# A six-sublayer decoder on one core: moved cross attention, norm, context keys and a tiled mask in the first half, moved projections, queries and bank releases in the second

## The diff under test

Nothing is computed differently, apart from the form of one matmul. In the first half:

- The causal mask is added into the scores' banks by four 64x64 by 64x512 matmuls, one for each quarter of the array, in place of two of 128x128 by 128x512.
- The context keys of group a are made in tile step 1 of the round, in pd, and kept alternately in `kq` and in `sq`; they were made in pc at the end of the round.
- The sum, statistics and norm of x1 are moved on VectorE from the end of one round into the first two steps of the next, and their root on ScalarE likewise. x1 is transposed after step 3 and not 2.
- In a tile step TensorE does the cross scores of the next tile and the attention of the tile before ahead of the cross attention. VectorE shifts the cross scores ahead of keeping the cross attention; ScalarE keeps z ahead of the exponential. The root of group b's first norm comes one step later.
- The normed rows of group b are transposed into pe and not into pa.

In the second half:

- Queries 1 and 3 and the transposes of queries 3 come one step of the keys earlier, attention 1 comes one step later.
- Three sums (x3, x4, x5) signal when their PSUM bank has been read, and the next writer waits for that and not for the statistics that follow.
- On ScalarE the latents and the values of attention 1 are kept ahead of an exponential, one root comes behind the copy of the values, and the last z is kept ahead of the square of the next group's queries.
- The output projection of tile 2 is moved to the end of the round, beside that of tile 3.

```diff
--- before.py
+++ after.py
@@ -221,7 +221,7 @@
         qg = kq[:, 0:2 * GT].rearrange("p (j n) -> p j n", n=GT)
-        kj = kq[:, 4 * GT:8 * GT].rearrange("p (j n) -> p j n", n=GT)
+        kj = [kq[:, 4 * GT:8 * GT].rearrange("p (j n) -> p j n", n=GT), sq]
         latt, cwt, tl = kq[0:R, 0:GT], kq[0:E8, GT:2 * GT], kq[:, 2 * GT:3 * GT]
@@ -300,6 +300,7 @@
...
         ones_set = sig("ones_set")
+        x3_summed, x4_summed, x5_summed = sig("x3_summed"), sig("x4_summed"), sig("x5_summed", 1, 1)
         x5_stat, x5_rstd, x5_ready, x5_turned, x5t_ready = (
@@ -321,7 +322,7 @@
         def _(sp):
             for ahead in (xb_ready, n_ready, n_turned, stat1, vx_made, r2_ready, peak_done, cn_ready, stored, yp_ready,
-                          x5_stat):
+                          x5_stat, x5_summed):
                 sp.sem_inc(ahead.sem, ahead.lead)
@@ -376,12 +377,15 @@
             def pass_a(b, a, x):
+                def context_keys():
+
+                    pe.wait_ge(c_loaded.sem, c_loaded.at(a, 16))
+                    pe.wait_ge(stat1.sem, stat1.at(a, 0))
+                    pe.matmul(pd[:, :], w("xk"), flat(c_in), start=True, stop=True).then_inc(kx_made.sem, 1)
+
                 def context():
-                    pe.wait_ge(c_loaded.sem, c_loaded.at(a, 16))
-                    pe.wait_ge(s_shifted.sem, s_shifted.at(a, TILES))
                     ctxt = flat(c_in)
-                    pe.matmul(pc[:, 512:1024], w("xk"), ctxt, start=True, stop=True).then_inc(kx_made.sem, 1)
                     for b in range(SEQ):
@@ -395,9 +399,9 @@
                 def turn_n():
                     pe.wait_ge(n_ready.sem, n_ready.at(b, 1))
-                    if a is not None:
-                        pe.wait_ge(z_kept.sem, z_kept.at(a, TILES))
-                    turn(pa[:, 512:1024], nrm, n_turned)
+                    if x is not None:
+                        pe.wait_ge(r2_ready.sem, r2_ready.at(x, 1))
+                    turn(pe_, nrm, n_turned)
                 def queries_x():
@@ -410,8 +414,6 @@
...
                               start=True, stop=True).then_inc(q_made.sem, 1)
-                    if p == 1 and x is not None:
-                        pe.wait_ge(kx_kept.sem, kx_kept.at(x, 1))
                     if p >= 2:
@@ -435,9 +437,11 @@
...
                         pe.wait_ge(s_shifted.sem, s_shifted.at(a, t))
-                    for c in range(2):
-                        pe.matmul(pc[:, 512 * c:512 * c + 512], ident16, causal_t, start=True, stop=False,
-                                  skip_group_check=True)
+                    for e in range(2):
+                        for b in range(2):
+                            r = slice(S * e, S * e + S)
+                            pe.matmul(pc[S * b:S * b + S, 512 * e:512 * e + 512], ident16[r, r], causal_t[r, :],
+                                      start=True, stop=False, skip_group_check=True)
                     for p in range(NP):
@@ -469,7 +473,7 @@
                 def project(t):
                     if t == 0:
-                        pe.wait_ge(stat1.sem, stat1.at(a, 0))
+                        pe.wait_ge(kx_kept.sem, kx_kept.at(a, 1))
                     pe.wait_ge(z_kept.sem, z_kept.at(a, t + 1))
@@ -492,7 +496,7 @@
...
                                 last = pe.matmul(pb[S * b:S * b + S, col:col + 256], qg[r, j, at:at + S],
-                                                 kj[r, :, at:at + S], start=True, stop=True)
+                                                 kj[x % 2][r, :, at:at + S], start=True, stop=True)
                     last.then_inc(sx_made.sem, 1)
                 def turn_x(t):
@@ -528,7 +532,7 @@
...
                     if x is not None:
-                        if p == 2:
+                        if p == 3:
                             turn_x1()
@@ -537,26 +541,30 @@
...
                         values(t)
+                    if a is not None and t == 1:
+                        context_keys()
                     if x is not None and t < TILES:
...
                         scores(t)
+                    if x is not None and t + 1 < TILES:
+                        scores_x(t + 1)
+                    if a is not None and 1 <= t < TILES:
+                        attend(t - 1)
                     if x is not None and t < TILES:
                         attend_x(t)
-                        if t + 1 < TILES:
-                            scores_x(t + 1)
                     if x is not None and t == TILES:
...
                         project_x()
-                    if a is not None and 1 <= t <= TILES:
+                    if a is not None and t == TILES:
                         attend(t - 1)
-                    if b is not None and t == TILES + 1:
-                        turn_n()
                     if a is not None and t >= 2:
                         project(t - 2)
+                    if b is not None and t == TILES:
+                        turn_n()
@@ -657,7 +665,7 @@
...
                     if t == 1:
-                        pe.wait_ge(x5_stat.sem, x5_stat.at(m, 0))
+                        pe.wait_ge(x5_summed.sem, x5_summed.at(m, 0))
                     if t >= 2:
@@ -781,7 +789,7 @@
                 def turn_cw():
                     pe.wait_ge(cw_ready.sem, cw_ready.at(f, 1))
-                    bank_free(x3_stat, n)
+                    bank_free(x3_summed, n)
                     for t in range(TILES):
@@ -815,23 +823,25 @@
...
+                            if p == 0:
+                                queries(m, 1)
                             if p == 1:
-                                queries(m, 1)
                                 turn_q(0)
...
                                 queries(m, 2)
-                            if p == 5:
-                                queries(m, 3)
-                            if p == 6:
-                                turn_q(2)
-                            if p == 8:
-                                turn_q(3)
                         if f is not None and c == 0:
...
                                 gate()
+                        if m is not None and c == 0:
+                            if p == 4:
+                                queries(m, 3)
+                            if p == 6:
+                                turn_q(2)
+                            if p == 7:
+                                turn_q(3)
                         if n is not None and c == 0:
@@ -860,7 +870,7 @@
...
                         else:
-                            experts(6, x4_stat)
+                            experts(6, x4_summed)
                     for i in range(1, 5):
@@ -876,7 +886,7 @@
...
                         if m is not None and c == 1 and i == 4:
-                            for t in range(TILES - 1):
+                            for t in range(TILES - 2):
                                 project_y(t)
@@ -895,6 +905,7 @@
...
                     turn_z(SEQ - 1)
+                    project_y(TILES - 2)
                     project_y(TILES - 1)
@@ -945,7 +956,7 @@
                 def keep_nt():
                     act.wait_ge(n_turned.sem, n_turned.at(b, 1))
-                    act.activation(tT[:, :], pa[:, 512:1024], ACT.Copy).then_inc(nt_ready.sem, 1)
+                    act.activation(tT[:, :], pe_[:, :], ACT.Copy).then_inc(nt_ready.sem, 1)
                 def keep_x1t():
@@ -961,7 +972,7 @@
                 def keep_kx():
...
                     for j in range(4):
-                        last = act.activation(kj[:, j, :], pc[:, 512:1024], ACT.Identity, scale=k("mask4", j, j + 1),
+                        last = act.activation(kj[a % 2][:, j, :], pd[:, :], ACT.Identity, scale=k("mask4", j, j + 1),
                                               bias=bxkm[:, j:j + 1])
@@ -986,7 +997,9 @@
...
                     if x is not None:
-                        if p == 2:
+                        if p == 1:
+                            root(x, stat1, "eps5", lnv, mv, rstd, rstd1)
+                        if p == 3:
                             keep_x1t()
@@ -995,16 +1008,18 @@
...
                         keep_px(t)
+                    if a is not None and t == 1:
+                        keep_kx()
+                    if a is not None and 1 <= t < TILES:
+                        keep_z(t - 1)
                     if a is not None and t < TILES:
                         exps(t)
-                    if b is not None and t == TILES - 1:
-                        rms_root()
                     if x is not None and t == TILES:
                         keep_zxt()
-                    if a is not None and t >= 1:
+                    if b is not None and t == TILES:
+                        rms_root()
+                    if a is not None and t == TILES:
                         keep_z(t - 1)
-                    if a is not None and t == TILES:
-                        keep_kx()
                     if x is not None and t + 1 < TILES:
@@ -1013,8 +1028,6 @@
...
```

(48 more changed lines are left out.)

## What the kernel has to compute

```python
x = layernorm(x + L0_attn(x))               # 16 heads of 64, scores masked causally, softmax over the QUERIES (axis=-2)
x = layernorm(x + L0_xattn(x, ctx, ctx))    # 16 heads of 8, keys and values from ctx
x = layernorm(x + L0_ffn(x))                # layernorm, quantised by max|xn| over everything, ternary weight
x = layernorm(x + L1_attn(x))               # latent = x @ W_basis.T, scores latent @ latent.T, causal softmax, 16 heads of 8
x = layernorm(x + L1_xattn(ctx, x, mask))   # queries from x, keys and values from [ctx, x], 16 heads of 64, RMS-normed q, k
x = layernorm(x + L1_ffn(x))                # 8 experts of 128x128, the 2 with the largest gate logits, + bias
...
def L0_attn(x):
    normed = x * rsqrt(mean(x * x, axis=-1) + EPS)
    q, k, v = split(normed @ W_qkv.T + b_qkv)
    scores = where(causal_mask, -inf, einsum('bqhd,bkhd->bhqk', q, k))
    attn = softmax(scores, axis=-2)
    z = einsum('bhqk,bkhd->bqhd', attn, v)
    return z.reshape(..., 1024) @ W_o.T + b_o
```

## Baseline

| | |
|---|---|
| time, median of 3 executions | 2904.91 us (2900.38 to 2905.92) |
| the profiled execution: its time, its span | 2897.81 us, 2895.7 us |
| TensorE matmul (PE) busy | 2502.5 us, 86% of the span |
| VectorE (DVE) busy | 1808.0 us, 62% |
| ScalarE (ACT) busy | 1344.2 us, 46% |
| GpSimd (POOL) busy | 585.9 us, 20% |
| mean granted TensorE clock | 0.963 of full speed |
| chain of work that ended last | PE 55%, DVE 27%, ACT 13%, issue 3% |

### Profiler output for the unedited kernel

The page is one execution under the profiler, slowest core; times in us unless marked ns, Lnnn a source line. Parts: engine busy times, 40 slices in busy tenths (PEclk is TensorE's granted clock), DMA queues, the critical chain, the costliest instruction groups (busy, mean ns, idle before and its releaser), DMA issues.

```text
span 2895.7 us, 74340 instructions
## 1 busy us (share of the span) xinstructions
PE 2502.5 (86%) x32496; PEld 1580.5 (55%) x32496; DVE 1808.0 (62%) x4229; ACT 1344.2 (46%) x2339; POOL 585.9 (20%) x583
## 2 busy tenths in 40 slices
PE   6989998899988873699899989989989999998995
PEld 3655565566665552365555655555555565555553
DVE  3676667776666662446666666665666666666554
ACT  2444444444444431355544555544545455555451
POOL 1132222222222321221121121121112112112010
PEclk9999999999999985699999999999999999999996
DMA  1000000000000000000000000000000000000000
GB/s 67 9 9 13 9 10 9 9 9 9 9 13 9 9 31 15 4 6 2 9 9 2 9 9 6 4 9 9 1 9 9 2 9 9 2 9 9 6 1 8
DMA packets 29218, 28.22 MB, mean 10 GB/s; under 512 B 1240, under 2 KB 26080, under 8 KB 28512
## 3 DMA queue, kind: packets, MB, share of 16 engines
q1 hardware_dynamic: 28896, 23.47, 2.7%
HBM read 19.27 MB, written 4.19 MB: 8 GB/s over the span
## 4 chain that ended last, share of the span: by engine, by line
PE 55%; DVE 27%; ACT 13%; issue 3%; POOL 0%; DMA 0%; SPq 0%; DVEq 0%; POOLq 0%; ACTq 0%
PE pa L712 5%; PE pa L764 4%; PE pe L805 4%; PE pc L732 3%; PE pa L428 3%; PE pc L685 3%; PE pb L745 3%; PE pc L417 3%; PE pc L447 3%; PE pa L411 3%; PE pb L501 2%; DVE small L1524 2%; DVE st L1588 2%; DVE small L1577 2%; PE pc L665 2%
## 5 line engine op out<-in xcount | busy, mean ns | idle before, releaser
L1332 POOL TENSOR_TENSOR sq<-kt 128x512 f32<-128x512 f32 x128 | 133.2, 1041 | 712.5 <-ACT kt L1085 565.3
L712 PE MATMUL pa<-wts,vblk 128*128 128x512 f32 x512 | 247.2, 605 | 22.5 <-ACT va L1100 22.5
L1252 POOL TENSOR_TENSOR va<-va,small 128x1024 f32<-128x1024 f32 x64 | 121.7, 1902 | 641.6 <-DVE small L1415 641.6
L1606 DVE TENSOR_TENSOR st<-pc,small 128x1024 f32<-128x1024 f32 x128 | 156.2, 1221 | 101.6 <-PE pc L732 87.8
L1661 DVE SCALAR_TENSOR_TENSOR y<-pe,small,y 128x128 f32<-128x128 f32 x448 | 157.1, 351 | 92.6 <-PE pe L805 79.0
L1106 ACT ACTIVATE st<-st,small 128x1024 f32<-128x1024 f32 x128 | 146.8, 1147 | 122.8 <-DVE st L1606 122.8
L805 PE MATMUL pe<-wts,tx 128*128 128x512 f32 x256 | 149.4, 667 | 44.4 <-ACT kq L1043 21.7
L712 PEld LDWEIGHTS pa<-wts,vblk 128*128 128x128 f32 x512 | 90.6, 189 | 146.3 <-issue 96.7
L1100 ACT ACTIVATE va<-pa 128x1024 f32<-128x1024 f32 x128 | 130.2, 1017 | 84.8 <-PE pa L712 84.6
L732 PEld LDWEIGHTS pc<-qt,kt 64*64 64x64 f32 x8192 | 131.1, 134 | 70.3 <-issue 57.9
L938 ACT ACTIVATE st<-st 128x1024 f32<-128x1024 f32 x64 | 67.6, 1057 | 217.0 <-DVE st L1407 217.0
(11 more groups left out here) (232 smaller groups left out, 5413.3 us busy)
## 6 DMA issues: line engine op xcount, KB each, us to landing
x_in<-x SPq DMA_DIRECT2D x16, 256.0 KB, 2.8
c_in<-ctx_t SPq DMA_DIRECT2D x16, 256.0 KB, 2.7
c_in<-ctx SPq DMA_DIRECT2D x16, 256.0 KB, 3.1
out<-zx SPq DMA_DIRECT2D x16, 256.0 KB, 2.4
wts<-weights_a SPq DMA_DIRECT2D x2, 1024.0 KB, 9.2
wts<-weights_b SPq DMA_DIRECT2D x1, 2048.0 KB
wts<-weights_a SPq DMA_DIRECT2D x1, 969.0 KB
wts<-weights_b SPq DMA_DIRECT2D x1, 807.5 KB
```

What stands on the lines that cost most here:

```text
L712: last = pe.matmul(pa[:, 512 * h:512 * h + 512], kvt[:, b, :], w("yv", 512 * h, 512 * h + 512), start=True, stop=True)
L1606: dve.tensor_tensor(st[:, b % 2, :].rearrange("p (e a n) -> p e a n", e=2, n=S), pc[:, :].rearrange("p (e a n) -> p e a n", e=2, n=S), by_ ...
```

## Forecast, written ahead of the run

The prediction took TensorE to set the pace. It summed 52 us from the first half and 70 from the second to 122, expected about a fifth back, leaving about 100 us: 2805 us, range 2750 to 2858.

## On the chip

New time over old: 0.9465, so faster.

The changed kernel took 2747.49 us (median; 2746.32 to 2748.38), against 2902.64 us of the kernel before, timed beside it. The ratio is 0.9465 with a 95% interval of 0.9449 to 0.9482: faster by 155 us, or 5.3%.

The account below looks back on a forecast made before the run.

Parts of the forecast that it names:

- TensorE sets the pace: Both halves: matmuls stand back to back, broken by short waits, so the gain is matmul time removed plus waits closed.
- The mask: First half: four quarter matmuls replace two full ones, saving about 0.25 us, 64 times, so 15 us.
- The context keys: First half: their 0.9 us matmul leaves the round's busy end and hides in the transposes' wait for the exponentials: 14 us.
- The first norm: First half: no longer between two rounds on VectorE and ScalarE, so the 18.5 us query-bank wait goes: 18 us.
- The order inside the tile steps: First half: the transposes' remaining wait for the exponentials, 33.7 us before, shrinks little because VectorE's passes come first: 5 us.
- The second half: Second half of the kernel: four waits, each met by one edit, together give 70 us.
- the values' wait for their bank: Second half: this 22.5 us wait shrinks by 18 us because the root moves behind the copy.
- the last projection's: Second half: this 17.5 us wait is filled by another projection, giving 16 us.
- The experts' wait for ScalarE: Second half: this 21.7 us wait, behind two ScalarE copies, gives 18 us by putting them ahead of the exponential.
- the transposes waiting for the scaled queries: Second half: this 37.4 us wait halves because the query chain starts earlier: 18 us.
- A fifth of the gain: Both halves: about a fifth of 122 us returns as new waits, VectorE being nearly as busy as TensorE in mid-round.
- The rival: Both halves: moved norm and later exponentials hold TensorE 2 to 3 us a round, about 2930 us; chance of slower 0.04.

## Looking back

### Why the prediction was right in direction and too small

**The main cause.** TensorE was the pace of the kernel and stood idle between its matmuls for other engines; the change closed those waits, above all in the first half. With only the first half changed the kernel took 2789.0 us against 2902.9, so the first half gave 114 us of the 155, and the second half 42. Undone one at a time from the changed kernel, four edits of the first half cost 34.7 us (the first norm's place), 34.3 us (the context keys' place), 22.7 us (the order inside the tile steps) and 13.3 us (the tiled mask): 105 us of the 114. The rest lies in edits that were not tried alone, such as the transposed rows in pe, or in how the edits add. A round of the first half shrank from 65.6 us (cross queries at 552.4 and 618.0 us) to 59.3 us (499.8 and 559.1 us). The listed waits in it went from 7.1 to 2.6 us and the mask saved 1.0 us. The remaining 0.8 us fits what a wait costs beyond its listed length: with the context keys put back, a listed wait of 0.52 us delayed the matmuls behind it by 0.80 us (2.47 us from the projection to the first queries where it is 1.78 without a wait, and 0.97 to the next where it is 0.86), and the round has three waits for other engines where it had six. That share is an estimate.

**TensorE sets the pace, so matmul time and closed waits add up.** Right. Nearly all of what the mask saved came through: 13.3 us measured, 15 us by the starts of the matmuls in 64 steps. But the sum lacked two terms: the share of a wait that is not listed, and TensorE's clock, below.

**The mask, forecast at 15 us.** Right, 13.3 us. The forecast's own figures, 0.53 us against 0.25 in 64 steps, give 18; the four quarter matmuls start 1.02 us behind the 128x128 transposes and the full ones 0.93, which takes 0.09 us a step back. The Trainium skill, TensorEngine Tiling, section "Tile-to-Partition Mapping", lists the 64x64 mode with four tiles, one for each pairing of operand and output halves; the trace agrees, as four matmuls take 0.24 us to the next start where two full ones took 0.53. The same page, under "Key Properties", says that a change of tiling mode drains the engine. The trace is in line with that, by the 0.09 us, without proving it.

**The context keys, forecast at 14 us.** They cost 34.3 us when put back, the largest miss, 20 us. The forecast counted TensorE's 0.86 us alone, and that part was exact: the transposes' wait grew from 1.34 to 2.20 us. It left out two things. ScalarE's four key copies (2.8 us) stood at the end of the round, ahead of the copy of the transposed rows on which the next round starts, which is a wait of 0.5 us a round. And the wait of 2.20 us brought stretches of half clock in 8 rounds, about 1.5 us each.

**The first norm, forecast at 18 us.** The mechanism was right and the size half: 34.7 us. With the norm put back at the end of the round, ScalarE stands idle for VectorE's statistics for 3.31 and 1.36 us before it copies the first queries, and TensorE waits 1.8 us for their bank, and then 0.2 us for the key bank. The forecast took 1.3 us a round from the trace of before, over a window of 14 rounds as if it were the whole kernel, and left out the key bank and what these waits cost beyond their listed length.

**The order inside the tile steps, forecast at 5 us.** Wrong: 22.7 us, of which some 14 us lie in the steady rounds. The forecast looked at the wait for the exponentials, which indeed stays: in 14 rounds it is 24.4 us with the old order, 27.4 with the new. What the new order closes is another wait, that of the values for the bank which z has to leave, 23.9 us with the old order and 6.5 with the new. The trace of before had it larger than the query bank's 18.5 us, and the forecast gave it no term:

```profile
PE pa L428 <- ACT zt L942: 21.4, 13, 1.7
```

The other 8 us of the 22.7 lie ahead of the first full round and between the halves. There the stretch of half clock is 133.1 us long with the old order, as in the kernel before, and 126.3 us with the new; what sets its length stays open.

**TensorE's clock, which got no term.** In steady rounds the granted clock is at its upper level, 2.4 GHz, but for short stretches at half of it, 1.2 GHz. In the first half of the kernel before there are seven. Each begins within 1.1 us after TensorE's longest wait of the round has ended, 2.6 us, though not every such wait has one behind it:

```profile
503.96 1.09 PE L501 MATMUL pb<-cst,stx 128*128 128x128 f32 x8 [2.60 <-ACT stx L970]
504.89 0.99 PE L439 MATMUL pc<-cst 128*128 128x512 f16 x2
505.82 1.99 PE L447 MATMUL pc<-qt,kt 64*64 64x64 f32 x64
```

The mean clock from 505.0 to 508.4 us is 0.51, and the last line takes 1.16 us in the next round, which has no such stretch. A round with one takes some 67 us where the others take 65.6, about 10 us in all. In the changed kernel, whose waits there are at most 1.34 us, the steady rounds of the first half have none. The second half went the other way. It had none before, with waits of 1.33 us at queries 1; the changed kernel waits 2.2 us there and has ten, as in the first pair of lines and not in the second:

```profile
1195.67 1.54 PE L681 MATMUL pa<-cst,st 128*128 128x128 f32 x8 [2.21 <-DVE st L1608]
1197.00 3.17 PE L673 MATMUL pc<-wts,kq 128*128 128x512 f32 x4
...
1399.52 1.09 PE L681 MATMUL pa<-cst,st 128*128 128x128 f32 x8 [2.21 <-DVE st L1608]
1400.44 1.88 PE L673 MATMUL pc<-wts,kq 128*128 128x512 f32 x4
```

Rounds of the second half took 104.0 us before, and as long, without such a stretch, when only the first half was changed. They take 100.1 us in the changed kernel without such a stretch and 101.8 us with one. Ten times 1.7 us is 17 us of the second half's gain given back. That the longer waits bring these stretches is read from where they stand; no run changed the clock alone.

**The second half, forecast at 70 us.** Too large, 42 us. Of its four terms two came out: in 1550 us the values' wait for their bank went from 22.5 us to nothing and the last projection's from 17.5 to nothing. The experts' wait for ScalarE went from 21.7 to 12.2, half of the 18 us forecast. The fourth, the transposes waiting for the scaled queries, was to halve and grew from 37.4 to 58.3 us. Three waits without a term, 27.6 us, went as well: attention 1 for the experts' scaling (11.7), and two for VectorE's statistics (10.1 and 5.8), which fits the earlier signals of the sums; no run undid these edits alone. As for the queries, the matmul was moved, the chain behind it wasn't. For queries 1, whose wait grew from 1.33 to 2.2 us a round, this is VectorE's own work, here in the changed kernel from the sum that follows the last projection:

```profile
1896.00 0.69 DVE L1771 TENSOR_TENSOR resx<-pa,xbx 128x512 f32<-128x512 f32 x1 [0.60 <-PE pa L772]
...
1897.93 1.19 DVE L1608 TENSOR_TENSOR st<-pc,small 128x1024 f32<-128x1024 f32 x1
1899.03 2.12 DVE L1550 TENSOR_SCALAR x_in<-resx,small 128x128 f32<-128x128 f32 x4
1901.66 1.22 DVE L1597 TENSOR_REDUCE small<-va 128x16 f32<-128x1024 f32 x1 [0.51 <-ACT va L1075]
...
1903.66 1.22 DVE L1608 TENSOR_TENSOR st<-pa,small 128x1024 f32<-128x1024 f32 x1
```

From that sum to the scaling of queries 1 it takes 7.7 us (1896.00 to 1903.66), all but half a microsecond of it busy; before, it was 7.1 us. Making the queries earlier can't shorten it. For queries 3 it is ScalarE's fixed order:

```profile
1914.88 0.60 ACT L1097 ACTIVATE sq<-pb 128x512 f32<-128x512 f32 x1 [1.54 <-PE pd L703]
1915.37 0.59 ACT L1098 ACTIVATE kt<-pb 128x512 f32<-128x512 f32 x1
1915.85 1.03 ACT L1075 ACTIVATE va<-pa 128x1024 f32<-128x1024 f32 x1
```

The queries are made by 1912.7 us, but their square (L1075) stands behind a key square that waits for the key sums, and starts at 1915.85; that order was not edited. TensorE now has less work left for the time after the key sums, so it waits longer, 1.60 us and not 1.10. The account of both waits is read from the traces; no run with these queries back in their old steps was made, so whether the two moves cost or give anything by themselves stays open.

**A fifth of the gain to come back as new waits.** Wrong for the first half, where no new wait of any size appeared and the whole sum came through. In the second half much more than a fifth came back: 21 us in the queries' wait, 11.5 us in a new one, the attention waiting for VectorE, and about 17 us in the half clock behind the queries' wait.

**The sum.** 52 us forecast for the first half, 114 measured; 70 for the second, 42 measured; less a discount of 22. The step that failed is the sizing of the first half's terms: the context keys (14 us forecast, 34.3 measured), the first norm (18 and 34.7) and the order inside the tile steps (5 and 22.7). The second half's overestimate, above all the queries' wait that was to halve and grew, offset part of that, and the discount on the whole took the time out of the range.

**The rival, slower by holding the key banks for the first norm and the attentions for later exponentials.** It fell: in the first half the changed kernel has no listed wait of TensorE for the key bank, nor for the transposes of x1. The attention of the second half did get its wait of 11.5 us, far from enough to undo the gain.

### What to carry to other kernels

Where one engine is the pace, read its waits in a steady round, list all of them and multiply by all the rounds: the 21 us wait of the values' bank, which got no term, closed by 17 us under the new order, and the wait for the exponentials, which got one, did not. For every operation that moves, count the work that moves with it on the other engines, since a queue that works in order passes a late copy on to everything behind it: a 0.86 us matmul and its four copies were worth 34 us in 16 rounds. Look at the granted clock behind the longest wait of a round as well: shortening the 2.6 us wait of the first half to 1.3 gave some 10 us back with the clock, and letting one grow from 1.33 to 2.2 us in the second half cost some 17. And moving a producer earlier helps only if each engine of the chain behind it can take it earlier: look at the fixed order there first.

### What the runs showed of the hardware

The four subtractions of 128x128 that the norm of x2 makes on VectorE became slower by being moved in time, without an edit to them. In the listing by shape (count, then busy us and mean ns of one), the changed kernel has:

```profile
L1401 DVE TENSOR_SCALAR x<-resx,small 128x128 f32<-128x128 f32 x64 | 46.3, 785 | 0.6 <-ACT small L994 0.6
```

and the kernel before:

```profile
L1389 DVE TENSOR_SCALAR x<-resx,small 128x128 f32<-128x128 f32 x64 | 17.8, 342 | 32.9 <-ACT small L983 32.9
```

The same instruction takes 785 ns in the mean and not 342, 28 us of VectorE time more. The mean hides two values: 15 of the 64 take 2.25 us, one in a round, and the other 49 take 0.33 to 0.35. The timeline of a round after shows what runs beside it:

```profile
547.84 3.01 DVE L1401 TENSOR_SCALAR x<-resx,small 128x128 f32<-128x128 f32 x4
548.00 2.25 POOL L1255 TENSOR_TENSOR vblk<-vblk,fold 128x1024 f32<-128x1024 f32 x1 [3.85 <-DVE vblk L1431]
```

The root now comes early enough for the norm to meet GpSimd's sum of 2.25 us; before, the norm began at 606.40 us and GpSimd's sum ran from 604.32 to 606.54. The Trainium skill, SBUF — State Buffer, section "Who interferes with whom", describes a port pair that VectorE and GpSimd share, which `tensor_scalar` can take and which the loser waits for until the other instruction is over. The trace agrees: the second of the four starts at 548.10 us, just after GpSimd's, and ends with it, at 550.35. No listed wait of TensorE in the steady rounds of the first half comes from these rows.
